# Attention in a fused transformer block: another order of TensorE's work behind the scores

### What is the reference?

```python
x = x + 0.5 * ffn(layernorm(x))
x = x + attn(layernorm(x))
x = x + 0.5 * ffn(layernorm(x))

def attn(x):                       # 16 heads of 64, N = 2048
    qkv = x @ W_qkv + b_qkv + x @ A_qkv @ B_qkv * 2
    q, k, v = split(qkv)
    p = softmax(q @ k.T * 64 ** -0.5)
    out = p @ v
    return out @ W_proj + b_proj + out @ A_proj @ B_proj * 2

def ffn(x):
    gf = global_net(x.mean(axis=1))    # needs the column sums of the normed input
    ...
```

### What was edited?

The values of two key tiles are multiplied behind every odd score tile, and the sums of two tiles and at most one or two projection products behind every even one, from the sixth tile on; the two halves of a weight merge stand behind tiles 12 and 14. A fifth PT buffer holds the exponentials for that long. The column sums of the normed tiles 0 to 10 are no longer TensorE matmuls but VectorE reductions over the transposed tile. On VectorE the eviction of the projection comes ahead of the softmax sums of the unit before, and the layer norm behind its division.

```diff
--- before.py
+++ after.py
@@ -471,7 +471,8 @@
 
     wpf = kb("wpf", [128, CH * D], F32, 4)
     Wp = kb("Wp", [128, CH * D], BF16, 74)
-    PT = [kb("PT%d" % i, [128, 2 * QBL], BF16, 122 + 2 * i) for i in range(4)]
+    PT = [kb("PT%d" % i, [128, 2 * QBL], BF16, o) for i, o in enumerate((122, 124, 126, 128, 206))]
+    NPT = len(PT)
     rec = [kb("rec%d" % i, [128, QBL], F32, 202 + 2 * i) for i in range(2)]
     ApT_sb = kb("ApT_sb", [8, D], BF16, 70)
     Bp_sb = kb("Bp_sb", [8, D], BF16, 72)
@@ -728,7 +729,8 @@
             elif what == "ap3":
                 t, = of
                 act.wait_ge(sem("n2rs"), NSL + t // 2 - 5)
-                act.wait_ge(sem("gs"), NT + t - 1)
+                if t > 12:
+                    act.wait_ge(sem("gs"), NT + t - 12)
                 wait_xt(act, t - 2, "f2")
                 act.activation(xn3[t % 2][:], xr[slot(t)][:], AF.Identity, bias=one(nmr, t), scale=one(rs, t)
                                ).then_inc(sem("f2ap"), 1)
@@ -900,11 +902,13 @@
                 dve.tensor_tensor(V, V, PS[0:128, 1024 * i:1024 * (i + 1)], ALU.subtract).then_inc(sem(f + "vd"), 1)
             elif what == "gs":
                 t, = of
-                dve.wait_ge(sem("gs"), 2 * NT)
+                dve.wait_ge(sem("gs"), NT + 5)
                 dve.tensor_copy(gcs[:, t * CH:NT * CH], PS[0:128, STB + t * CH:STB + NT * CH])
             elif what == "proj":
                 gi, = of
                 dve_proj(dve, gi, L2B[gi % 2])
+                if gi % 2 == 1:
+                    dve_ln3(dve, gi // 2)
             elif what == "tq":
                 dve.wait_ge(sem("f1uv"), 6 * NSL)
                 for i in range(2):
@@ -1286,17 +1290,13 @@
         dve.wait_ge(sem("bound"), BD_BC)
         dve.tensor_copy(biasP[:], PS[0:128, LOWB:LOWB + H // 2]).then_inc(sem("bound"), 1)
 
-    TASK = 10
-    PARTS = {8: (0, 1, 2, 3), 12: (4, 5, 6, 7)}
-    PARTS_LAST = {4: (0, 1, 2, 3), 8: (4, 5, 6, 7)}
+    MERGE = {12: 0, 14: 1}
+    ONE = {6: (0,), 8: (1,), 10: (2,), 12: (3,), 14: (4,), 16: (5, 6), 18: (7,)}
+    ONE_LAST = {6: (0,), 8: (1,), 10: (2, 3), 12: (4, 5), 14: (6, 7)}
 
     def slot(t):
 
         return t % 3 if t < 14 else t - 11
-
-    def parts(pp):
-
-        return PARTS_LAST if pp == NPP - 1 else PARTS
 
     def pv_bank(pp):
         return 2048 + 1024 * (pp % 2)
@@ -1307,15 +1307,14 @@
 
     def gs_of(pp):
 
-        return (pp - 11) // 2 if pp >= 11 and pp % 2 == 1 else None
-
-    def pe_merge(pe, kc):
-
-        for half in range(2):
-            o = free_bank(kc) + 512 * half
-            pe.wait_ge(sem("ap"), 32)
-            pe.matmul(PS[0:128, o:o + 512], ApT_sb[0:8, kc * 128:(kc + 1) * 128],
-                      Bp_sb[0:8, half * 512:(half + 1) * 512], start=True, stop=True).then_inc(sem("wb_mm"), 1)
+        return 10 if pp == NPP - 1 else (pp - 12) // 2 if pp >= 12 and pp % 2 == 0 else None
+
+    def pe_merge(pe, kc, half):
+
+        o = free_bank(kc) + 512 * half
+        pe.wait_ge(sem("ap"), 32)
+        pe.matmul(PS[0:128, o:o + 512], ApT_sb[0:8, kc * 128:(kc + 1) * 128],
+                  Bp_sb[0:8, half * 512:(half + 1) * 512], start=True, stop=True).then_inc(sem("wb_mm"), 1)
 
     def dve_merge(dve, kc):
         dve.wait_ge(sem("wpf%d" % (kc // 2)), 16)
@@ -1346,24 +1345,72 @@
         dve.wait_ge(sem("p_mm"), gi + 1)
         dve.drain()
         dve.tensor_tensor(part, PS[0:128, o:o + 512], part, ALU.add).then_inc(sem("p_ev"), 1)
-        if half == 1:
-            dve.drain()
-            dve_stats(dve, x, mv, t)
-        if half == 1 and t < 12:
+
+    def dve_ln3(dve, t):
+
+        x = xr[slot(t)]
+        dve.drain()
+        dve_stats(dve, x, mv, t)
+        if t < 12:
             dve_rstd1(dve, mv, rs, t)
             if t >= 2:
-                dve.wait_ge(sem("gs"), NT + t - 1)
                 wait_xt(dve, t - 2, "f2")
             dve.drain()
             dve.tensor_scalar(xn3[t % 2][:], x[:], mv[:, 2 * t:2 * t + 1], one(rs, t), ALU.subtract, ALU.mult
                               ).then_inc(sem("f2ap"), 1)
 
+    def pe_values(pe, pp, kt):
+
+        p, o = pp % CH, pv_bank(pp)
+        if kt == 0:
+            if pp >= 2:
+                pe.wait_ge(sem("t_norm"), pp - 1)
+            if 1 <= pp <= 8:
+                pe.wait_ge(sem("wb"), 2 * pp)
+        for k in (kt, kt + 1):
+            for h in range(2):
+                v = k * D + (2 * p + h) * 64
+                pe.matmul(PS[64 * h:64 * h + 64, o:o + QBL], vals[:, v:v + 64],
+                          PT[(pp * KT + k) % NPT][:, h * QBL:(h + 1) * QBL], start=(k == 0), stop=(k == KT - 1),
+                          tile_position=(0, 64 * h))
+
+    def pe_sums(pe, pp, kt):
+
+        o = pv_bank(pp)
+        if kt == 0 and pp >= 9:
+            pe.wait_ge(sem("p_ev"), pp - 8)
+        for i in range(4):
+            h = i % 2
+            mm = pe.matmul(PS[32 * i:32 * i + 32, o + 512:o + 512 + QBL], ones_c[:, 0:32],
+                           PT[(pp * KT + kt + i // 2) % NPT][:, h * QBL:(h + 1) * QBL],
+                           start=(kt == 0), stop=(kt == KT - 2), tile_position=(0, 32 * i))
+        if kt == KT - 2:
+            mm.then_inc(sem("t_pv"), 1)
+
+    def pe_one(pe, pp, n):
+
+        if pp < CH:
+            if n in MERGE:
+                if pp:
+                    pe.wait_ge(sem("t_norm"), pp)
+                pe_merge(pe, pp, MERGE[n])
+            return
+        parts = (ONE_LAST if pp == NPP - 1 else ONE).get(n, ())
+        if 0 in parts:
+            pe.wait_ge(sem("t_sum"), pp)
+            if pp == CH:
+                pe.wait_ge(sem("wb"), 2 * CH)
+        if CH - 1 in parts:
+            pe.wait_ge(sem("t_norm"), pp)
+        if parts:
+            pe_proj(pe, pp - CH, free_bank(pp) + 512, parts)
+
     def pe_attn(pe):
         pe.wait_ge(sem("ev"), 24 * NQB)
         pe.wait_ge(sem("bound"), BD_BIAS)
-        for g in range(NPP * KT + 2):
+        for g in range(NPP * KT + 3):
             if g >= 2:
-                pe.wait_ge(sem("t_exp"), g - 1)
+                pe.wait_ge(sem("t_exp"), min(g - 1, NPP * KT))
             if g < NPP * KT:
                 pp, kt = divmod(g, KT)
                 qb, p = divmod(pp, CH)
@@ -1375,45 +1422,12 @@
                                    QB[qb][64 * h:64 * h + 64, p * QBL:(p + 1) * QBL],
                                    start=True, stop=True, tile_position=(64 * h, 0))
                 mm.then_inc(sem("t_st"), 1)
-            if g < 2:
-                continue
-            pp, kt = divmod(g - 2, KT)
-            p = pp % CH
-            if kt == 0:
-                if pp >= 2:
-                    pe.wait_ge(sem("t_norm"), pp - 1)
-                if 1 <= pp <= 8:
-                    pe.wait_ge(sem("wb"), 2 * pp)
-                if pp and gs_of(pp - 1) is not None:
-                    pe.wait_ge(sem("gcv"), gs_of(pp - 1) + 1)
-            o = pv_bank(pp)
-            for h in range(2):
-                v = kt * D + (2 * p + h) * 64
-                pe.matmul(PS[64 * h:64 * h + 64, o:o + QBL], vals[:, v:v + 64],
-                          PT[(g - 2) % 4][:, h * QBL:(h + 1) * QBL], start=(kt == 0), stop=(kt == KT - 1),
-                          tile_position=(0, 64 * h))
-            if kt == 1 and pp >= 9:
-                pe.wait_ge(sem("p_ev"), pp - 8)
-            if kt % 2 == 1:
-                for i in range(4):
-                    h = i % 2
-                    mm = pe.matmul(PS[32 * i:32 * i + 32, o + 512:o + 512 + QBL], ones_c[:, 0:32],
-                                   PT[(g - 3 + i // 2) % 4][:, h * QBL:(h + 1) * QBL],
-                                   start=(kt == 1), stop=(kt == KT - 1), tile_position=(0, 32 * i))
-            if kt == KT - 1:
-                mm.then_inc(sem("t_pv"), 1)
-            if kt == TASK and pp:
-                pe.wait_ge(sem("t_norm"), pp)
-            if kt == TASK and pp < CH:
-                pe_merge(pe, pp)
-            if kt == TASK and gs_of(pp) is not None:
-                pe.wait_ge(sem("f2ap"), gs_of(pp) + 1)
-                pe_gs(pe, xn3[gs_of(pp) % 2], free_bank(pp))
-            if pp >= CH and kt in parts(pp):
-                pe.wait_ge(sem("t_sum"), pp)
-                if pp == CH:
-                    pe.wait_ge(sem("wb"), 2 * CH)
-                pe_proj(pe, pp - CH, free_bank(pp) + 512, parts(pp)[kt])
+            if g >= 3 and g % 2 == 1:
+                pe_values(pe, *divmod(g - 3, KT))
+            if g >= 4 and g % 2 == 0:
+                pe_sums(pe, *divmod(g - 4, KT))
+                pp, n = divmod(g - 4, KT)
+                pe_one(pe, pp, n + 4)
 
     def act_attn(act):
         act.wait_ge(sem("bound"), BD_BIAS)
@@ -1422,16 +1436,19 @@
             p = pp % CH
             s0 = 1024 * (g % 2)
             act.wait_ge(sem("t_st"), g + 1)
-            act.activation(PT[g % 4][:], PS[0:128, s0:s0 + 1024], AF.Exp, bias=biasP[:, p:p + 1], scale=0.125
```

(31 more changed lines are left out.)

### What did one profiled run look like?

One profiled execution on the slowest core, in us unless ns is written; L12 is line 12 of the kernel. 1 busy time (PEld: TensorE's weight loads), 2 busy tenths in 40 slices (PEclk: granted clock), 3 DMA queues, 4 the chain that ended last, 5 costly groups with the idle time before them and its releaser, 6 DMA issues.

```text
span 1366.0 us, 22995 instructions; the slowest of 8 cores (1357.6 to 1366.0 us)
## 1 busy us (share of the span) xinstructions
PE 1175.0 (86%) x7682; PEld 548.5 (40%) x7682; DVE 786.0 (58%) x1366; ACT 899.0 (66%) x1161; POOL 127.4 (9%) x157
## 2 busy tenths in 40 slices
PE   3578778888898999888899999999998979799984
PEld 1245545544343443222223323333332335566663
DVE  5664879846204201255556666666765674588884
ACT  2454456554334132999999999999998824566654
POOL 3100011112101000000100000000000200001101
PEclk9778989989899999999999999999999999999997
DMA  9995368987803000300101131113110356355843
GB/s 189 199 134 120 78 139 140 154 139 110 184 0 62 1 0 4 152 1 1 47 12 44 44 55 59 40 40 56 54 41 23 89 98 145 72 124 131 179 109 123
DMA packets 178273, 115.85 MB, mean 85 GB/s; under 512 B 144096, under 2 KB 158176, under 8 KB 177648
## 3 DMA queue, kind: packets, MB, share of 16 engines
q1 hardware_dynamic: 152016, 58.23, 22.8%
q0 software_dynamic: 26144, 56.15, 17.9%
HBM read 68.79 MB, written 25.17 MB: 69 GB/s over the span
## 4 chain that ended last, share of the span: by engine, by line
PE 46%; ACT 23%; issue 10%; DMA 7%; DVE 6%; DVEq 4%; SPq 2%; POOL 0%; ACTq 0%; POOLq 0%
ACT PT L1425 19%; PE PS L642 9%; PE PS L1176 8%; PE PS L603 5%; DMA f1hT<-f1hb 5%; PE PS L1373 4%; PE PS L1189 4%; PE PS L1334 4%; PE PS L1392 4%; PE PS L653 2%; PE PS L1400 2%; DMA f1xl<-xs 2%; SPq L1072 2%; DMA f2hT<-f2hb 1%; PE PS L1201 1%
## 5 line engine op out<-in xcount | busy, mean ns | idle before, releaser
L1425 ACT ACTIVATE PT<-PS,biasP 128x1024 bf16<-128x1024 f32 x512 | 520.3, 1160 | 19.3 <-PE PS L1373 19.3
L1373 PE MATMUL PS<-Q,K 64*128 64x512 bf16 x1024 | 201.1, 383 | 45.2 <-ACT PT L1425 39.9
L1392 PE MATMUL PS<-PT,vals 128*64 128x512 bf16 x1024 | 209.0, 405 | 0.6 <-ACT PT L1425 0.6
L1373 PEld LDWEIGHTS PS<-Q,K 64*128 64x128 bf16 x1024 | 57.6, 92 | 178.3 <-issue 178.1
L642 PE MATMUL PS<-f1hT,wcn 128*128 128x256 bf16 x768 | 102.5, 299 | 20.6 <-DMA f1hT<-f1hb 17.8
L1436 DVE RECIPROCAL rec<-rec 64x512 f32<-64x512 f32 x32 | 107.0, 3345 | 3.3 <-issue 0.4
L1392 PEld LDWEIGHTS PS<-PT,vals 128*64 128x64 bf16 x1024 | 56.1, 106 | 117.4 <-issue 117.4
L1400 PE MATMUL PS<-PT,ones_c 128*32 128x512 bf16 x1024 | 102.6, 391 | 0.0
L642 PEld LDWEIGHTS PS<-f1hT,wcn 128*128 128x128 bf16 x768 | 80.5, 107 | 39.3 <-issue 22.6
L642 PE MATMUL PS<-f2hT,wcn 128*128 128x256 bf16 x768 | 91.1, 279 | 4.2 <-DMA f2hT<-f2hb 3.4
L1440 DVE TENSOR_TENSOR Q<-PS,rec 32x512 bf16<-32x512 f32 x128 | 87.9, 687 | 3.7
(11 more groups left out here) (240 smaller groups left out, 1623.5 us busy)
## 6 DMA issues: line engine op xcount, KB each, us to landing
f1xl<-xs POOLq DMA_DIRECT2D x22, 512.0 KB, 10.8
x1d<-f1xl POOLq DMA_DIRECT2D x16, 512.0 KB, 6.1
xr<-x1d SPq DMA_DIRECT2D x16, 512.0 KB, 3.5
x2d<-xr SPq DMA_DIRECT2D x16, 512.0 KB, 3.2
f2xl<-x2d POOLq DMA_DIRECT2D x16, 512.0 KB, 4.8
y<-f2xl POOLq DMA_DIRECT2D x16, 512.0 KB, 3.8
wpf<-Wpj SPq DMA_DIRECT2D x4, 1024.0 KB, 9.7
f1wcn<-cw POOLq DMA_DIRECT2D x2, 1024.0 KB, 17.4
```

Source lines behind the costliest of these rows:

```text
L1373: mm = pe.matmul(PS[0:128, s0 + 512 * h:s0 + 512 * h + QBL], KB[kt // 4][64 * h:64 * h + 64, ko:ko + 128], QB[qb][64 * h:64 * h + 64, p * ...
L1392: pe.matmul(PS[64 * h:64 * h + 64, o:o + QBL], vals[:, v:v + 64], PT[(g - 2) % 4][:, h * QBL:(h + 1) * QBL], start=(kt == 0), stop=(kt == ...
L1425: act.activation(PT[g % 4][:], PS[0:128, s0:s0 + 1024], AF.Exp, bias=biasP[:, p:p + 1], scale=0.125).then_inc(sem("t_exp"), 1)
```

### What were the times without the change?

| what | before |
|---|---|
| time, median of 3 runs | 1372.18 us (1366.26 to 1372.62) |
| the profiled execution's own time | 1367.6 us |
| its span, slowest core | 1366.0 us |
| TensorE busy | 1175.0 us (86%) |
| ScalarE busy | 899.0 us (66%) |
| VectorE busy | 786.0 us (58%) |
| first and last start of an attention exponential | 547.0 and 1084.3 us |
| ScalarE's share of the chain that ended last | 23%, 19% in the exponentials |

### Did it help?

New time over old: 0.9872, so faster.

| | before | after |
|---|---|---|
| time, median | 1372.18 us | 1353.42 us |
| ratio to before | | 0.9872 (0.9848 to 0.9895) |
| span of the slowest core in the profile | 1366.0 us | 1351.9 us |
| first start of an attention exponential, median of 8 cores | 541.8 us | 540.8 us |
| from the first to the last start, median | 537.9 us | 515.4 us |

The kernel is 1.3% faster. Times are medians of all runs, while the ratios leave out the runs in which one half of the cores ran at a lower clock and took longer. The last three rows are worked out on each core of the profiled run from the starts of the exponentials and the span. They split the result: the stretch of the exponentials became 22.5 us shorter, the way from there to the end 7.2 us longer. The first part of the kernel is within 1 us of what it was.

The account below looks back on a forecast made before the run. The prediction took ScalarE's 512 exponentials, busy for 520.3 us, to set the pace of the attention stage. Its terms, -15 us for the stretch and +3.4 us for the end, gave about -12 us: 1360 us, range 1352 to 1370 us.

Parts of the forecast that it names:

- The main cause: Attention stage: products bunched behind one tile make exponentials start late, 0.26 us and 0.42 us per head pair.
- The term for the stretch: Attention stage, ScalarE's exponentials: of 19.3 us idle time, all that can be won there, some 15 us go.
- The split of the idle time: Before the exponentials: 0.68 us in each of 24 head pairs, 16.3 us of 19.3; the other 3 us left.
- off the path: VectorE's new reductions of the transposed tiles were held not to lengthen the kernel; no time was added for them.
- the work of TensorE fits the pace of ScalarE: Attention steps: odd 1.02 us plus even 0.94 us, 1.96 us against 2.03 us for two exponentials; fits barely.
- The slower way: Attention: changing between products and tiled matmuls costs 0.2 us more per two steps; 22 us lost, about 1382 us; slower 0.09.
- The term for the end: End of attention: tile 11's layer norm behind the last division exposes 4.91 us; division about 1.5 us sooner; adds 3.4 us.

### Why was the prediction nearly right, and where its terms were not?

The time was forecast as 1360 us, 12 us less than before; it came to 1353.42 us, inside the stated range of 1352 to 1370 us, and faster as forecast. Its two terms, for the stretch of the exponentials and for the end, were both too small, in opposite directions.

**The main cause was named rightly.** The prediction put the gain down to products bunched behind one tile. ScalarE's exponentials set the pace of the attention, and they started late because TensorE did four projection products in a row between two scores. With the eight products of a unit put back in two lumps of four, and all else as changed, the kernel took 1369.57 us, 0.9995 of the kernel before, and the stretch from the first to the last start of an exponential went from 515.4 to 531.8 us; 537.9 us was the stretch before the change. The lumps account for 16.4 us of the 22.5 us by which the stretch became shorter. The other 6.1 us are about what two more things cost before the change: one wait for a division, 3.73 us of idle time, and the column sums on TensorE, beside which the lumps cost some 14 us of idle time where they cost 12 us in the kernel that has them back without the column sums. That is an estimate from the two traces; neither was undone alone. Pairing the values of two tiles is not the main cause: with one tile's values at a time and the products still spread the stretch was 517.0 us and the time 1357.16 us.

**The term for the stretch was mis-sized: -15 us against a measured -22.5 us.** The prediction said that the idle time in front of the exponentials, 19.3 us, is all the change can win there. On the slowest core the stretch became 21.8 us shorter, 16.8 us of it idle time. A late start costs more than its idle time. Exponentials in a run start every 1.005 us; one that stands alone takes 1.11 us, so each break also loses 0.105 us of overlap, which the profile shows as busy time. 52 breaks before are 5.5 us and 4 breaks after 0.4 us, about the 5.1 us by which the busy time fell, from 520.3 to 515.2 us. The Trainium skill (ScalarE: Activation LUTs, section "What ACT_TABLE_LOAD costs") states an overlap of about 93 ns for instructions of ScalarE that follow each other; the trace's 0.105 us agrees roughly.

**The split of the idle time was wrong.** The prediction took 0.68 us of idle time for each of the 24 units with products, 16.3 us in all, and left the other 3 us. The 0.68 us came from a unit with column sums, and most units lost less: the lumps cost about 14 us in the trace before. Another 3.73 us were one event, which the prediction did not see: in the unit 28 TensorE waited 2.31 us for a division that VectorE had begun late, with the scores behind that wait, and went on at a granted clock of 0.59. The change removes this event too, as TensorE no longer stands still for a division in the stage. What was rightly left is the start of the stage, 1.7 us before and 2.0 us after. A break of 0.52 us is new; one of VectorE's reductions, which the prediction held to be off the path, stands ahead of the eviction that caused it. Idle time fell by 16.8 us, from 19.3 to 2.5 us, not by 15.

**That the work of TensorE fits the pace of ScalarE held, with more room than thought.** The prediction put two steps, one of them with a product, at 1.96 us against 2.03 us for two exponentials; they took 1.85 us against 2.01 us. An odd step with the values of two tiles was put at 1.02 us from two separate groups of values; it took 0.88 us, since four such matmuls in a row take 0.56 us, not 0.68 us. The slower way, in which changes between kinds of matmul eat the room, did not come. A single product in a step costs 0.32 us rather than the 0.26 us forecast, and still fits.

**The term for the end was mis-sized: +3.4 us against a measured +7.2 us.** That the layer norm of tile 11, put behind the last division, delays TensorE was right: TensorE's wait there rose from 2.46 to 6.11 us, and the first projection product came 15.5 us behind the last start of an exponential instead of 11.7 us, 3.8 us later. That is near the 3.4 us of the forecast, which stopped there. Behind the wait the clock stood at 0.50 when the products began, and the first 16 of them took 4.90 to 6.50 us on the cores, where before they took 3.61 us on six cores and 5.04 and 5.07 us on two. The place of the layer norm is not all of it: moved ahead alone it brought the way to the end from 289.0 to 287.1 us in the profile, and the timed runs show no gain. Moved ahead together with products that end two steps sooner it brought the way to 281.4 us, where it was 281.8 us before the change, and the median of a run's eight core spans from 1345.6 to 1348.3 us down to 1337.3 to 1342.8 us over the runs. The order at the end is thus the cause of the loss; how much of it the earlier products would recover alone was not tried. With both put back the products behind the wait still took 5.3 us on five cores, so the slower products are not shown to be what made the end longer. The first products' delay of 3.8 us and their slower pace, 1.4 us by the medians of the cores, leave some 2 us of the loss, which build up later in the second feed-forward sublayer and were not traced to one place.

**The sum came near partly by luck, as two errors cancelled in part.** The stretch gave 7.5 us more than forecast, the end took 3.8 us more. On the cores' medians that is -22.5 + 7.2 = -15.3 us, with 1 us less ahead of the attention; the timed ratio puts the gain at 17.6 us, between 14.4 and 20.9. Had the end cost only the 3.4 us of the forecast, the time would be about 1349.6 us by this estimate (1353.42 - 3.8), below the range; with the order of the end put back as before the change the kernel took 1348.77 us.

### What carries over to other kernels?

Where one engine sets the pace and another feeds it a fixed step ahead, work put between two feeds must fit the step: the eight products of a unit caused no late start as one or two behind every second tile, and as two lumps of four they made the stage 16.4 us longer over 24 units. Price a late start at its idle time plus the overlap that it breaks, which is read from the length of a run of instructions divided by their number, against the length of one alone. When work is moved within a loop, follow the last round by itself: there what the loop hides stands in the open, and an engine that waits may also come back at a lower clock.

### What did the runs show of the hardware?

A group of matmuls costs a fixed part besides its matmuls. One projection product between other kinds of matmul took 0.32 us (1001.08 to 1001.40 in the trace after), two took 0.54 us and four 0.97 us: about 0.22 us each and some 0.1 us for the change. In the same way the values of two tiles took 0.56 us at once and twice 0.34 us apart, an estimate of 31 us for the 256 pairs. TensorE's busy time on the page moved by more, since the modelled ends of neighbouring groups overlap: it fell by 48.7 us for the values (209.0 to 160.3 us) and rose by 22.6 us for the products (64.7 to 87.3 us), some of that by the lower clock behind the wait at the end.

How long TensorE waits does not tell by itself at which clock it goes on. At the end of the attention, behind 2.12 us without work, the next 16 products took 5.3 us on five cores (on one of these the granted clock was 0.50 from 1076 to 1079) and 3.61 us on three (1.00 on one of these). Behind 2.46 us they took 3.61 us on six and about 5 us on two; behind 4.13 us and 6.11 us they took 4.90 us or more on all eight. Within the attention of the kernel before, behind one wait of 2.31 us, the next four products took 1.33 to 1.89 us on all eight cores instead of 1.04 us; on the slowest core the granted clock was 0.59 there.
